# The product-key lookup of image 0 beside image 1's heads: another slot plan, the candidate sums in two parts, and its VectorE steps ahead of the slot's mark pass

**Profile.** One profiled execution on the slowest core, in us unless ns is written; L12 is line 12 of the kernel. 1 busy time (PEld: TensorE's weight loads), 2 busy tenths in 40 slices (PEclk: granted clock), 3 DMA queues, 4 the chain that ended last, 5 costly groups with the idle time before them and its releaser, 6 DMA issues.

```text
span 1166.7 us, 17222 instructions; the slowest of 8 cores (1159.0 to 1166.7 us)
## 1 busy us (share of the span) xinstructions
PE 945.7 (81%) x5532; PEld 739.7 (63%) x5532; DVE 931.5 (80%) x3602; ACT 672.3 (58%) x988; POOL 139.2 (12%) x259
## 2 busy tenths in 40 slices
PE   3689999999999989989889978556654458799996
PEld 2578999999889877667667755423433334555554
DVE  1389999889787967889889988879999578877751
ACT  1388888888789877767667764132222131444443
POOL 0000000000000001022223123023654000000000
PEclk9899999999999999989889999577777567888887
DMA  4222012220222012022020200100000000000000
GB/s 111 66 55 55 19 37 55 55 48 8 55 55 55 15 41 55 1 55 53 4 55 1 55 1 1 23 6 1 1 1 0 1 0 1 1 1 1 1 7 13
DMA packets 27127, 31.21 MB, mean 27 GB/s; under 512 B 15555, under 2 KB 20766, under 8 KB 27038
## 3 DMA queue, kind: packets, MB, share of 16 engines
q1 hardware_dynamic: 25734, 29.01, 11.6%
q10 hardware_dynamic: 1304, 1.11, 0.4%
HBM read 4.36 MB, written 0.52 MB: 4 GB/s over the span
## 4 chain that ended last, share of the span: by engine, by line
PE 45%; DVE 39%; ACT 5%; issue 5%; POOL 2%; SPq 1%; DMA 1%; POOLq 0%; DVEq 0%; ACTq 0%
PE ps L1442 36%; PE ps L1648 6%; DVE stage L1169 4%; DVE rings L1083 4%; DVE top L1150 3%; DVE best L1167 3%; DVE rings L1080 3%; DVE sims L1147 2%; DVE stage L1370 2%; DVE sims L1126 2%; DVE pt_rest L1097 2%; POOL stage L619 2%; ACT pt_high L695 1%; DVE top L1122 1%; ACT rings L695 1%
## 5 line engine op out<-in xcount | busy, mean ns | idle before, releaser
L1083 DVE CUSTOM_DVE_ANT_0 rings<-rings 114x1025 f32<-114x1025 f32 x144 | 177.5, 1232 | 5.0
L695 ACT ACTIVATE rings<-ps 114x1026 f32<-114x1026 f32 (+1 forms) x146 | 150.0, 1028 | 44.3 <-PE ps L1481 22.4
L793 ACT ACTIVATE rings<-rings,rowmax 114x1025 f32<-114x1025 f32 x144 | 165.1, 1146 | 10.8 <-DVE rowmax L1083 10.8
L1648 PE MATMUL ps<-ident,rings 114*114 114x114 f32 x1296 | 151.7, 263 | 10.6 <-DVE pt_rest L1097 5.5
L1648 PEld LDWEIGHTS ps<-ident,rings 114*114 114x114 f32 x1296 | 135.7, 135 | 33.8 <-issue 25.8
L1442 PE MATMUL ps<-pt_whole,v_whole 114*128 114x342 f32 x432 | 140.6, 463 | 0.0
L890 ACT ACTIVATE big<-ps 114x684 f32<-114x684 f32 (+1 forms) x108 | 75.5, 739 | 102.2 <-PE ps L1442 101.0
L1370 DVE TENSOR_REDUCE stage<-ps 114x1 f32<-114x342 f32 (+1 forms) x216 | 99.1, 508 | 35.5 <-PE ps L1442 35.4
L1080 DVE TENSOR_SCALAR rings<-rings 114x1025 f32<-114x1025 f32 x144 | 101.9, 708 | 31.5 <-ACT rings L695 30.5
L619 POOL TENSOR_TENSOR stage<-top 114x16 f32<-114x16 f32 (+5 forms) x144 | 41.0, 322 | 640.5 <-DVE top L1130 567.1
L1442 PE MATMUL ps<-k_both,q_high 128*114 128x342 f32 x432 | 112.2, 369 | 6.4 <-DMA q_rest<-kq_rest 6.4
(11 more groups left out here) (261 smaller groups left out, 1726.4 us busy)
## 6 DMA issues: line engine op xcount, KB each, us to landing
q_high<-kq_high SPq DMA_DIRECT2D x32, 256.5 KB, 4.9
q_rest<-kq_rest SPq DMA_DIRECT2D x32, 256.5 KB, 4.9
k_both<-kq_high SPq DMA_DIRECT2D x16, 256.5 KB, 3.0
k_both<-kq_rest SPq DMA_DIRECT2D x16, 256.5 KB, 4.0
base<-in_position_table SPq DMA_DIRECT2D x1, 513.0 KB
w_vo<-in_L_attn_Wv ACTq DMA_DIRECT2D x1, 512.0 KB
w_o<-in_L_attn_Wo ACTq DMA_DIRECT2D x1, 512.0 KB
routes<-in_L_ffn_W_q SPq DMA_DIRECT2D x2, 256.0 KB
```

Source lines behind the costliest of these rows:

```text
L695: return nc.scalar.activation(dst, src, ACT.Copy)
L793: nc.scalar.activation(mring[:, u % 3, 0:SEQ], mring[:, u % 3, 0:SEQ], ACT.Exp, bias=rowmax[:, u % UNITS:u % UNITS + 1], scale=-1.0, accum ...
L1083: nc.vector.tensor_tensor_reduce(out=mring[:, s % 3, 0:SEQ], in0=ring[:, s % 3, 0:SEQ], in1=mring[:, s % 3, 0:SEQ], scale=-1.0 / math.sqrt ...
L1648: last = nc.tensor.transpose(ps[0:T, at:at + T], mring[:, u % 3, T * kt:T * (kt + 1)], ident[0:T, 0:T])
```

**Timings so far.**

| what | before |
|---|---|
| median of 3 runs | 1195.61 us (1167.44 to 1222.45) |
| the profiled execution | 1168.54 us |
| its span, slowest core (6) | 1166.7 us |
| spans of the eight cores | 1159.0 to 1166.7 us |
| mean granted TensorE clock, core 6 | 0.892 |
| PE busy / DVE busy / ACT busy / POOL busy | 81% / 80% / 58% / 12% |
| the chain that ended last, by engine | PE 45%, DVE 39%, ACT 5%, issue 5%, POOL 2% |

**Reference program.**

```python
h = tokens(x) + position                                  # 1025 x 128 per image
h = h + layer_norm(attention(norm(h), heads=8))           # a score of exactly 0 is masked
# the lookup, for each token and each of 8 heads:
q = (norm(h) @ W_q)                                       # two halves of 64
sim = einsum('pbnhd,hkpd->pbnhk', q, keys)                # 64 keys for each half
sx, ix = top_k(sim[0], 16);  sy, iy = top_k(sim[1], 16)
all_scores = sx[..., :, None] + sy[..., None, :]
scores, pk_idx = top_k(all_scores, 16)
g = gelu(einsum('bnd,bnhkd->bnhk', norm(h), down_embed[pk_idx]))
h = h + einsum('bnhk,bnhkd->bnd', softmax(scores) * g, up_embed[pk_idx])
# then a second attention, masked by an argmin over image 0, and a routed attention
```

**Patch.** The tables of the lookup's plan are written for 18 slots and three tiles, from slot 90 on and no longer from 92. `LOOK_STEPS` gives each of VectorE's twelve steps a slot, `POOL_STEPS` each of GpSimd's four, `EXP_SLOTS` the exponentials. The candidate sums come in two parts, between which GpSimd can do something for another tile. VectorE's steps of a slot stand ahead of the wait for the scores and the zero mark, and behind the slot's first splits and the add of an output chunk. The steps of image 0's two layer norms before the lookup are put in six slots (79 to 84) and no longer in nine (79 to 87). The drain is 12 slots long and no longer 10, in every engine's loop (shown once). In the diff, blank lines are left out.

```diff
@@ -58,7 +58,8 @@
 MASKED = -1.0e9
 TOKENS_SLOT = UNITS - NT
-LOOK_SLOT = UNITS + 20
+LOOK_SLOT = UNITS + 18
+LAST_SLOTS = 12
 STATS_SLOT = 11
 RSTD_SLOT = STATS_SLOT + NT
 NORM_SLOT = 50
...
@@ -70,25 +71,38 @@
 WHOLE_HEADS = range(H0, IMAGES * H0)
+SIM_SLOTS = (0, 3, 5)
+LOOK_PERIOD = 18
+LOOK_STEPS = ((1, 1, 2, 4, 4, 5, 7, 8, 8, 9, 12, 17),
+              (6, 6, 7, 10, 10, 11, 14, 16, 17, 18, 21, 25),
+              (13, 13, 14, 15, 15, 16, 20, 21, 21, 23, 27, 29))
+POOL_STEPS = ((5, 6, 10, 14), (11, 12, 19, 22), (16, 17, 25, 27))
+EXP_SLOTS = (7, 13, 18)
+
+
 def sim_slot(n):
-    return LOOK_SLOT + NT * (n // 3) + 2 * (n % 3)
+    return LOOK_SLOT + NT * (n // 3) + SIM_SLOTS[n % 3]
+
+
+def tile_start(t):
+
+    return LOOK_SLOT + LOOK_PERIOD * (t // 3)
 def look_steps(slot):
-    found = []
-    for t in range(NT):
-        a, b = sim_slot(2 * t), sim_slot(2 * t + 1)
-        after = sim_slot(2 * t + 3) + 4 if t + 1 < NT else b + 9
-        at = [a + 1, a + 1, a + 2, b + 1, b + 1, b + 2, b + 3, b + 3, b + 4, b + 4, b + 6, after]
-        found += [(t, step) for step, where in enumerate(at) if where == slot]
-    return found
+    return [(t, step) for step in range(12) for t in range(NT) if tile_start(t) + LOOK_STEPS[t % 3][step] == slot]
+
+
+def pool_steps(slot):
+
+    return [(t, step) for step in (3, 2, 0, 1) for t in range(NT) if tile_start(t) + POOL_STEPS[t % 3][step] == slot]
 def look_exps(slot):
-    return [t for t in range(NT) if slot == sim_slot(2 * t + 1) + 4]
+    return [t for t in range(NT) if tile_start(t) + EXP_SLOTS[t % 3] == slot]
 def lookahead_jobs():
...
@@ -609,24 +623,27 @@
                 ins.then_inc(pool_seq, 1)
                 pool.wait_ge(pool_seq, done[0])
-            def candidates(n):
-
-                pool.wait_ge(top_ready, 2 * n + 2)
+            def candidates(n, parts=(0, 1)):
+
                 sums, logits = cand[:, n % 2, :, :], prob_of(n)
                 sx, sy = top[:, n % 2, 0, :, :], top[:, n % 2, 1, :, :]
+                if 0 in parts:
+                    pool.wait_ge(top_ready, 2 * n + 2)
                 for i in range(SINGLES):
-                    w = RUN[i]
-                    nc.gpsimd.tensor_tensor(sums[:, :, START[i]:START[i] + w],
-                                            sx[:, :, i:i + 1].broadcast_to([T, NE_HEADS, w]),
-                                            sy[:, :, 0:w], ALU.add)
-                w = TOPK - SINGLES
-                nc.gpsimd.tensor_tensor(sums[:, :, START[SINGLES]:NCAND], sx[:, :, SINGLES:TOPK],
-                                        sy[:, :, 0:1].broadcast_to([T, NE_HEADS, w]),
-                                        ALU.add).then_inc(cand_ready, 1)
-                pool.wait_ge(cand_ready, n + 1)
-
-                nc.gpsimd.tensor_tensor(logits, sums, sums[:, :, 0:1].broadcast_to([T, NE_HEADS, NCAND]),
-                                        ALU.subtract).then_inc(logit_ready, 1)
+                    if (0 if i < 4 else 1) in parts:
+                        w = RUN[i]
+                        nc.gpsimd.tensor_tensor(sums[:, :, START[i]:START[i] + w],
+                                                sx[:, :, i:i + 1].broadcast_to([T, NE_HEADS, w]),
+                                                sy[:, :, 0:w], ALU.add)
+                if 1 in parts:
+                    w = TOPK - SINGLES
+                    nc.gpsimd.tensor_tensor(sums[:, :, START[SINGLES]:NCAND], sx[:, :, SINGLES:TOPK],
+                                            sy[:, :, 0:1].broadcast_to([T, NE_HEADS, w]),
+                                            ALU.add).then_inc(cand_ready, 1)
+                    pool.wait_ge(cand_ready, n + 1)
+
+                    nc.gpsimd.tensor_tensor(logits, sums, sums[:, :, 0:1].broadcast_to([T, NE_HEADS, NCAND]),
+                                            ALU.subtract).then_inc(logit_ready, 1)
             def weigh(n):
...
@@ -644,15 +661,16 @@
                 nc.gpsimd.tensor_tensor(w, w, over.broadcast_to([T, NE_HEADS, NCAND]),
                                         ALU.mult).then_inc(wnorm_ready, 1)
-            def first_lookup():
-
-                for t in range(NT + 1):
-                    if t < NT:
-                        candidates(t)
-                    if t >= 1:
-                        normalise_weights(t - 1)
-                    if t < NT:
-                        weigh(t)
+            def stream():
+
+                for s in range(STREAM + LAST_SLOTS + LOOK_PERIOD):
+                    for t, step in pool_steps(s):
+                        if step < 2:
+                            candidates(t, (step,))
+                        elif step == 2:
+                            weigh(t)
+                        else:
+                            normalise_weights(t)
             def second_lookup():
...
@@ -1017,22 +1035,19 @@
                 elif s == UNITS + 7:
                     dve.wait_ge(y_added, CHUNKS)
                     stats_of(y)
+                    rstd(POST_EPS)
                 elif s == UNITS + 8:
-                    rstd(POST_EPS)
-                elif s == UNITS + 9:
                     link(normalise(y, y))
-                elif s == UNITS + 10:
                     dve.wait_ge(late_loaded, NLATE[0])
                     link(nc.vector.tensor_tensor(y[:], y[:], over_tiles(gamma_t), ALU.mult))
+                elif s == UNITS + 9:
+                    link(nc.vector.tensor_tensor(y[:], y[:], over_tiles(beta_t), ALU.add))
+                    link(nc.vector.tensor_tensor(h[:], h[:], y[:], ALU.add))
+                elif s == UNITS + 10:
+                    stats_of(h)
                 elif s == UNITS + 11:
-                    link(nc.vector.tensor_tensor(y[:], y[:], over_tiles(beta_t), ALU.add))
+                    rstd(LN_EPS)
                 elif s == UNITS + 12:
-                    link(nc.vector.tensor_tensor(h[:], h[:], y[:], ALU.add))
-                elif s == UNITS + 13:
-                    stats_of(h)
-                elif s == UNITS + 14:
-                    rstd(LN_EPS)
-                elif s == UNITS + 15:
                     normalise(y, h).then_inc(look_ready, 1)
             def stream():
...
@@ -1073,6 +1088,8 @@
                                 sum_[:, t, :], ps[0:T, 7 * BANK + j * D:7 * BANK + (j + 1) * D],
                                 rrec[:, at + j:at + j + 1], sum_[:, t, :], ALU.mult, ALU.add)
                         last.then_inc(y_added, 1)
+                    for t, step in look_steps(s):
+                        look_step(t, step)
                     if s < STREAM:
                         dve.wait_ge(score_sb, s + 1)
                         if s >= 3:
...
@@ -1101,8 +1118,6 @@
                         if is_split(JOBS[i]):
                             rest(i)
                     beside_stream(s)
-                    for t, step in look_steps(s):
-                        look_step(t, step)
             def attended():
```

More of the change, by code:

```diff
@@ L70 @@
 WHOLE_HEADS = range(H0, IMAGES * H0)
+SIM_SLOTS = (0, 3, 5)
[5 more added lines that the diff above has]
+EXP_SLOTS = (7, 13, 18)
 def sim_slot(n):
-    return LOOK_SLOT + NT * (n // 3) + 2 * (n % 3)
+    return LOOK_SLOT + NT * (n // 3) + SIM_SLOTS[n % 3]
+def tile_start(t):
+    return LOOK_SLOT + LOOK_PERIOD * (t // 3)
 def look_steps(slot):
-    found = []
-    for t in range(NT):
-        a, b = sim_slot(2 * t), sim_slot(2 * t + 1)
-        after = sim_slot(2 * t + 3) + 4 if t + 1 < NT else b + 9
-        at = [a + 1, a + 1, a + 2, b + 1, b + 1, b + 2, b + 3, b + 3, b + 4, b + 4, b + 6, after]
-        found += [(t, step) for step, where in enumerate(at) if where == slot]
-    return found
+    return [(t, step) for step in range(12) for t in range(NT) if tile_start(t) + LOOK_STEPS[t % 3][step] == slot]
+def pool_steps(slot):
+    return [(t, step) for step in (3, 2, 0, 1) for t in range(NT) if tile_start(t) + POOL_STEPS[t % 3][step] == slot]
 def look_exps(slot):
-    return [t for t in range(NT) if slot == sim_slot(2 * t + 1) + 4]
+    return [t for t in range(NT) if tile_start(t) + EXP_SLOTS[t % 3] == slot]
 def lookahead_jobs():
     jobs = [(-1, 0, "p", 0, c) for c in range(NC)] + [(-1, 0, "m", 0, c) for c in range(4)]
-    for s in range(STREAM + 10):
+    for s in range(STREAM + LAST_SLOTS):
         head, r = s // NT, s % NT
@@ L672, in second_lookup @@
                         nc.gpsimd.memset(q_odd[head_rows[0], :, :].bitcast(FP32), 0.0).then_inc(pads_zero, 1)
-            first_lookup()
+            stream()
             pool.wait_ge(wexp_ready, 1)
```

**Predicted.** VectorE at 95% busy was taken as the ceiling, a gain of 21 us within a supply of about 28; less small new waits, 18 us, with norms and drain at nothing: 1168.5 - 18 = 1150.5 us, between 1134 and 1174.

**Effect.** Faster: a run takes 1.0% less time than it did.

| what | before | after |
|---|---|---|
| median of the runs in one comparison | 1181.53 us (1167.21 to 1222.45) | 1155.26 us (1154.68 to 1156.0) |
| the profiled execution | 1168.54 us | 1155.24 us |
| its span, slowest core | 1166.7 us (core 6) | 1153.5 us (core 0) |
| spans of the eight cores | 1159.0 to 1166.7 us | 1145.2 to 1153.5 us |
| mean granted TensorE clock of that core | 0.892 | 0.898 |

The ratio is 0.9897, with a 95% interval from 0.9873 to 0.9921: about 1.0% faster, or 12 us. (The medians lie further apart, since half of the runs of before fell into an execution with a lower clock on one die; the ratio leaves those out.)

A forecast was written before the change was run, and what follows sets the result against it.

The forecast's parts named there:

- neither engine is the limit alone: Image 1's heads beside the lookup, 450 to 720 us: in 270 us TensorE is busy 237.9 and VectorE 236.4.
- The step that failed: The denser layer norms of slots 79 to 84 and the drain, two slots longer, were put at nothing.
- ceiling of 21 us: Image 1's heads beside the lookup: VectorE at 95% busy needs 249 us for its 236.4, a gain of 21.
- new waits: In each slot the mark and its exponential stand behind lookup steps; small, 3 us, leaving 18 of the 21.
- supply of 28 us: Image 1's heads beside the lookup: most of 19.9 us of TensorE halts, some of 6.6 us GpSimd waits, some clock.
- a few us of clock: Image 1's heads beside the lookup: TensorE clock lost behind halts comes back, a few us of the 28.
- The fear on the slow side: Late probabilities delay TensorE's transposes 0.5 us in some 53 slots, 27 us, giving 1195 us; slower by over 2%: 0.07.

**Why the kernel is 1.0% faster, and where the prediction was wrong.**

**The main cause.** The even plan is the cause of the gain. In the 47 slots from 96 to 143 the lookup steps were piled into a few slots, up to 5.4 us of them in one go, and behind such piles the add of an output chunk was late and TensorE waited for it; VectorE was busy 87.5% of 251.2 us. Spread over all slots, with the lookup steps behind the mark as before, the same stretch takes 222.9 us and VectorE is busy 96.4% of it. With everything as changed it takes 225.5 us. With the old, piled plan merely started two slots earlier it took 258.5 us, so a shift is not what gives the gain; other places for the piles were not tried. The prediction called the stretch one in which neither engine is the limit alone, with VectorE as the ceiling once the steps are spread, at 95% busy. That was right: 96.2% was measured.

**The step that failed** is the one that said that the denser layer norms of slots 79 to 84 and the drain come to nothing; it left the early start out altogether. Together they gave back half of the gain. Up to slot 96 the changed kernel lost 8.7 us. The dense norms alone cost 3.4 us of it (put into the kernel before by themselves, slots 78 to 90 went from 54.8 to 58.2 us and the whole stayed within its uncertainty of before, 1170.6 beside 1166.6 us). The start of the lookup two slots earlier, with the old plan, cost 4.2 us more in slots 78 to 90 (62.4 us) and gave 1.6 us back by slot 96, as some work only moved: 2.6 us net. Of the 2.7 us that are left, the order of the steps makes about 1.2 (from slot 78 to 96 the kernel with the steps behind the mark needs 90.4 us where the changed one needs 91.6), and the rest lies in what cores of one kernel differ by, 1.6 us. The drain cost 3.7 us: the last two tiles' steps lie as far apart in the empty slots as in the full ones, and stood behind an add that waited 4.9 us for TensorE. Packed one to six slots earlier, they gave 3.2 us of it back (the drain from 25.1 to 21.9 us, the kernel 1152.2 us).

**The size.** The prediction took 18 us for the whole, from 1168.5 to 1150.5 us; 12 us came (1155.26 us, ratio 0.9897), inside its range. That the time came so near is luck, as two misses hid each other: slots 96 to 143 gave 25.7 us and not 18, and the two ends took back 8.7 and 3.7 us where nothing was set down. The 18 was a ceiling of 21 us, from VectorE at 95%, less 3 us for new waits. The 3 was about right for this stretch, where the new order took 2.6 us; the 21 was too small, since the even plan with the lookup steps behind the mark gave 28.3 us. The forecast also counted from the execution at 1168.5 us while the median of before that stood beside it was 1195.61 us, so that the same 1150.5 us is a fall of 1.5% from the one and of 3.8% from the other; the kernel became 1.0% faster.

**One row of waits is not the sum of them.** The prediction built its supply of 28 us from TensorE's halts behind the add of an output chunk (19.9 us), VectorE's waits for GpSimd (6.6 us) and a few us of clock. The halts behind the add did go, to 1.4 us. But 14.1 us of others came ahead of the chunk's transposes, 11.1 of them for ScalarE's copy of the similarities. In all, window less busy time, TensorE was idle for 30.2 us of the stretch before and 14.7 us after. That is 15.5 us; another 10.3 us came from its matmuls, which were busy for 210.7 us and not 221.0 at a higher clock, where the prediction had set a few us. With the lookup steps behind the mark again, ten halts of 11.4 us stood behind the add, but next to nothing ahead of the transposes: TensorE was idle for 12.7 us, and the kernel was faster, 1149.5 us. With the new order put alone into the kernel before, the halts behind the add fell to 12.5 us, 8.7 us came for ScalarE's copy of the values, TensorE was idle for 27.5 us, and only 3.5 us of the stretch went (1165.5 us, no measurable difference). So the sum follows the stretch in all four kernels (it must, but for the clock, as the rest is the same work), and the one row does not. VectorE's idle time fell as well, 31.4 us before, 8.6 after and 7.9 with the steps behind the mark. The runs do not separate the two; VectorE, busy 96%, is the fuller engine, and at a halt of TensorE of 3.09 us the chain of waits ran on VectorE throughout.

**The order of mark and lookup steps costs time in the even plan.** The prediction allowed 3 us of "small new waits" for it. ScalarE's exponential waited 28.6 us for the row maximum, against 4.7 us with the steps behind the mark. TensorE's transposes of the probabilities hardly felt it (0.2 us in the whole lookup), but ScalarE copied the similarities later, and for that copy TensorE waited 11.1 us against 0.9. From slot 78 to the end of the lookup, the changed kernel needs 342.2 us and the one in the old order 336.9. Of these 5.3 us, 2.6 lie in slots 96 to 143, 1.5 in the drain and 1.6 between slots 90 and 96 (where cores of the same kernel differ by up to 1.3 us), less 0.4 ahead of slot 90. That the order costs this time is shown. How much of it comes by way of ScalarE's late copy is not, since that wait grew by 10.2 us, TensorE's whole idle time by 2.0 us and the stretch by 2.6 us. The fear on the slow side, 0.5 us lost in every slot, did not come: 2.6 us in 47 slots is 0.06 us in each.

**The candidates in two parts did nothing**: with one part the kernel took 1156.4 us beside 1155.3, and the stretch 225.5 us both times. That VectorE no longer waits for GpSimd (5.3 us in that stretch before) must come from the new slots or the new order of GpSimd's work, which were not tried apart.

**The clock.** Before, behind a halt of 4.27 us two similarity matmuls took 2.05 us, where 1.02 us was usual. The granted clock was 0.50 there (510.6 to 513.0 us), the lower of the two levels, 1.2 and 2.4 GHz. With fewer and shorter halts, the granted clock of the stretch went from 0.94 to 0.98. The Trainium skill, "TensorE: Matmul & The Clock Gate", Part 1, says that the clock falls to half after idle time and comes back after busy time; the trace agrees. TensorE's busy time in the stretch fell with it from 221.0 to 210.7 us; how much of that reached the kernel's time no run separates.

**What to carry to other kernels.**

When side work is woven into a stream that keeps two engines nearly full, spread it evenly over the fuller engine, and read the gain from the whole idle time of each engine over the stretch (window less busy time), not from one row of the waits. Here VectorE went from 87.5% to 96.2% busy, which went with 26 us. The one row that the prediction had counted fell to 1.4 us, while another rose to 11.1; and a version with 11.4 us in that row, but less idle time in all, was faster. Cost the ends apart from the middle: what is packed closer to make room for an earlier start, and a plan that keeps its stride when the stream has run out, took back half. Then try the order inside a slot by itself; here the side work did better behind what the next engine waits for.

**What the runs showed of the hardware that was not expected.**

VectorE's row-maximum pass, which reads two operands from SBUF, took 1.23 us as a rule and 1.76 us in seven of the 47 slots from 96 to 143 of the changed kernel. In each of these an operation of GpSimd (L661 or L645) was under way when the pass began. DVE, and below it POOL, around one of them in the changed kernel (start, us, what):

```profile
569.80 1.76 DVE L1100 CUSTOM_DVE_ANT_0 rings<-rings 114x1025 f32<-114x1025 f32 x1
```

```profile
569.28 1.21 POOL L661 TENSOR_TENSOR routes<-routes,look_over 114x400 f32<-114x400 f32 x1 [14.30 <-DVE look_over L1195]
570.46 2.18 POOL L653 TENSOR_SCALAR stage<-stage 114x400 f32<-114x400 f32 x1
```

The pass began while GpSimd's product was running and took 0.53 us longer; GpSimd's next operation, issued during the pass, took 2.18 us where 1.21 was usual, and ended 1.08 us after the pass. The Trainium skill, "SBUF — State Buffer", section "SBUF: two separate sides", says that a VectorE operation with two SBUF inputs and a GpSimd operation that reads SBUF shut each other out for a whole instruction on a shared pair of ports. These rows agree to within 0.2 us: had the pass begun its 1.23 us only when GpSimd's product ended at 570.49 us, it would have ended at 571.72, and it ended at 571.56. In slots 96 to 143 the passes take 1323 ns on average in the changed kernel and 1251 ns with the lookup steps behind the mark, 62.2 beside 57.6 us, while the zero mark takes 32.3 beside 34.8 us:

```profile
L1100 DVE CUSTOM_DVE_ANT_0 rings<-rings 114x1025 f32<-114x1025 f32 x47 | 62.2, 1323 | 1.6
L1097 DVE TENSOR_SCALAR rings<-rings 114x1025 f32<-114x1025 f32 x46 | 32.3, 702 | 0.9
```

The first rows are the changed kernel's, the next two those of the kernel with the steps behind the mark:

```profile
L1098 DVE CUSTOM_DVE_ANT_0 rings<-rings 114x1025 f32<-114x1025 f32 x46 | 57.6, 1251 | 1.6
L1095 DVE TENSOR_SCALAR rings<-rings 114x1025 f32<-114x1025 f32 x46 | 34.8, 756 | 1.1 <-ACT rings L713 0.6
```

So where the lookup steps stand also decides which VectorE pass meets GpSimd. In the sum it hardly matters here: 94.5 beside 92.4 us for both passes, and 1.3 of these 2.1 us is one row-maximum pass more in the first window.
